# Cross attention with 8-wide heads: 128-row maximum tiles against pairs of 32-row matmuls

**Trace summary.** How to read it: one execution, slowest core, us unless ns; L and a number is a source line. 1 busy time by engine, 2 the same in 40 slices (tenths; PEclk the granted TensorE clock), 3 DMA queues, 4 the chain that set the end, 5 groups by cost and what they waited for, 6 DMA issues and landing times.

```text
span 2254.4 us, 38782 instructions
## 1 busy us (share of the span) xinstructions
PE 2109.3 (94%) x15096; PEld 1489.8 (66%) x15096; DVE 1295.5 (57%) x2372; ACT 1217.9 (54%) x3228; POOL 392.8 (17%) x340
## 2 busy tenths in 40 slices
PE   6999998899899999999998888999999888999998
PEld 4666665555677777777765566666656555666665
DVE  5666761242677777777742465766613546666651
ACT  1466564571566666666643724565650742655654
POOL 5000100031221212211002650101000652001000
PEclk9999999999999999999999988999999988999999
DMA  3324211001000000000001034232100004242210
GB/s 98 84 51 100 52 41 65 26 1 30 21 21 12 19 13 21 11 21 1 1 1 49 1 69 90 51 85 66 41 2 32 1 11 101 51 100 52 64 28 8
DMA packets 21076, 89.92 MB, mean 40 GB/s; under 512 B 5882, under 2 KB 6686, under 8 KB 20510
## 3 DMA queue, kind: packets, MB, share of 16 engines
q1 hardware_dynamic: 20638, 87.25, 15.9%
q0 software_dynamic: 256, 0.19, 0.0%
HBM read 33.33 MB, written 0.41 MB: 15 GB/s over the span
## 4 chain that ended last, share of the span: by engine, by line
PE 76%; DVE 9%; ACT 7%; issue 3%; DMA 3%; SPq 1%; POOL 1%; ACTq 0%; POOLq 0%; DVEq 0%
PE PS L568 10%; PE PS L303 9%; PE PS L1028 9%; PE PS L1046 9%; PE PS L611 9%; PE PS L1013 6%; PE PS L476 5%; DVE mx L669 4%; ACT PT L634 3%; PE PS L507 3%; PE PS L488 3%; PE PS L479 2%; PE PS L327 2%; PE PS L754 2%; ACT Pe L851 1%
## 5 line engine op out<-in xcount | busy, mean ns | idle before, releaser
L669 DVE TENSOR_REDUCE mx<-PS 128x1 f32<-128x482 f32 (+1 forms) x936 | 562.3, 648 | 265.8 <-PE PS L476 169.7
L634 ACT ACTIVATE PT<-PS 128x400 f32<-128x400 f32 (+1 forms) x1152 | 503.5, 517 | 334.4 <-PE PS L568 334.2
L568 PE MATMUL PS<-Qbd,Kcat 128*128 128x400 f32 (+1 forms) x1152 | 403.8, 391 | 20.3 <-ACT PT L634 17.2
L476 PE MATMUL PS<-Kcat,Qbd 128*128 128x482 f32 (+1 forms) x864 | 368.0, 443 | 20.6 <-DMA Kcat<-kl 8.1
L568 PEld LDWEIGHTS PS<-Qbd,Kcat 128*128 128x128 f32 (+1 forms) x1152 | 213.4, 187 | 158.9 <-ACT PT L634 111.5
L1101 DVE TENSOR_REDUCE mx<-PS 128x1 f32<-128x482 f32 (+3 forms) x312 | 205.3, 658 | 151.7 <-PE PS L1028 151.0
L1069 ACT ACTIVATE P<-PS,shift 128x482 f32<-128x482 f32 (+1 forms) x288 | 189.4, 658 | 75.6 <-DVE shift L1105 75.6
L611 PE MATMUL PS<-PT,Vaug 128*32 128x200 f32 (+1 forms) x4608 | 228.9, 339 | 0.0
L1076 ACT ACTIVATE Ph<-PS 128x512 fp32r<-128x512 f32 (+4 forms) x312 | 178.9, 576 | 86.3 <-PE PS L1013 86.1
L1110 DVE TENSOR_TENSOR Pl<-PS,Ph 128x512 fp32r<-128x512 f32 (+4 forms) x312 | 205.4, 660 | 10.2 <-ACT Ph L1076 9.4
L476 PEld LDWEIGHTS PS<-Kcat,Qbd 128*128 128x128 f32 x864 | 164.6, 195 | 66.7 <-issue 23.9
(11 more groups left out here) (156 smaller groups left out, 2923.3 us busy)
## 6 DMA issues: line engine op xcount, KB each, us to landing
Kcat<-kh SPq DMA_DIRECT2D x192, 180.5 KB, 3.8
Kcat<-kl SPq DMA_DIRECT2D x96, 180.5 KB, 5.1
ctxT<-in_ctxT SPq DMA_DIRECT2D x24, 541.5 KB, 4.2
raw<-in_ctxN SPq DMA_DIRECT2D x8, 576.0 KB, 3.7
raw<-in_ctxT SPq DMA_DIRECT2D x8, 541.5 KB, 4.1
WF<-in_wf SPq DMA_DIRECT2D x1, 4096.0 KB, 12.3
W<-in_w SPq DMA_DIRECT2D x1, 2688.0 KB, 8.8
W<-in_w SPq DMA_DIRECT2D x1, 1664.0 KB, 7.0
```

The source lines that it names most:

```text
L476: last = pe.matmul(out, Qbd[r][:, t // 3, q0:q0 + 128], Kcat[r][:, t // 3, part], start=True, stop=True)
L568: pe.matmul(PS[0:TC[c], 4 + k % 3, 0:GQ], Kcat[po][:, g, TO[c]:TO[c] + TC[c]], Qbd[po][:, g, :], start=True, stop=True).then_inc(sem("st8" ...
L634: act.activation(pt_of(c)[0:TC[c], GQ * g:GQ * (g + 1)], PS[0:TC[c], 4 + k % 3, 0:GQ], ACT.Exp, scale=S8).then_inc(sem("exp8"), 1)
L669: dve.tensor_reduce(mx8[0:rows, u // 3, u % 3:u % 3 + 1], PS[0:rows, u % 3, 0:MC[u % 3]], AX.X, ALU.max).then_inc(sem("max_read8"), 1)
```

**Starting point.**

- time, median of 3: 2262.57 us (2259.43 to 2263.18)
- the profiled execution: 2256.24 us, its span 2254.4 us
- PE busy: 2109.3 us (94%)
- DVE busy: 1295.5 us (57%)
- ACT busy: 1217.9 us (54%)
- POOL busy: 392.8 us (17%)
- mean granted TensorE clock: 0.971
- PE on the chain that ended last: 76%

**Task.**

```python
q = h @ q_w + q_b            # (8, 16, 100, 8)
k = enc @ k_w + k_b          # (8, 16, 1444, 8)
v = enc @ v_w + v_b
attn = einsum('bhtd,bhsd->bhts', q, k) * 8 ** -0.5
attn = softmax(where(enc_mask, -inf, attn))      # the mask in block 3 alone
out = einsum('bhts,bhsd->bhtd', attn, v)
```

**Patch.** The rows of a group are laid out anew: head j of a group owns rows 32j to 32j+31 (8 features x 4 parts: two of high keys, one of low keys, and the ones, mask and maximum rows). A maximum score then needs only its head's 32 rows, and a unit is a pair of heads in one key part: two matmuls of 32 rows x 100 columns of weights onto two banks, read by one reduction over both. The 13th tile, its copies and its buffers go. The query weights are reordered on GpSimd, the bias and the loads of the key rows use a partition stride of 4. The loop has 48 steps, a pair on each even one. The weighted sum of a chunk is issued by itself, where two chunks stood together. The maxima use two pairs of banks (0 to 3), and key and value projections, the turned maxima, the sums and the broadcast share banks 4 to 6 with the scores in one rotation. The warm-up matmuls of the first iterations are more.

```diff
-        HEAD = 9
-        KP = [3, 7, 11, 15]
-        VP = [19, 23, 27]
-        TURN = UNITS - HEAD + 3
-        ST_STEPS = 33
-        RECIP = ST_STEPS + 4
+        HEAD = 6
+        STEPS = 2 * PAIRS
+        NEXT = STEPS - 2 * HEAD
+        KP = [2, 5, 8, 11]
+        VP = [18, 21, 24]
+        TURN = NEXT + 2
+        ST_STEPS = 40
+        SUMS, BCAST = ST_STEPS + 4, ST_STEPS + 6
...
+        def bank8(kind, i, k=0):
+            return 4 + ROTA.index((kind, i, k)) % 3
...
-        def pe_unit8(pe, n, u, g, r, first, second):
-            t, k = u // 3, u % 3
-            wait(pe, "max_read8", g, u - 2)
+        def pe_pair8(pe, n, v, g, r, first, second):
+            pair, k, a = v // 3, v % 3, 2 * (v % 2)
+            wait(pe, "max_read8", g, v - 1)
             if first:
-                warm(pe, u % 3, 14 if u == 0 else 1)
-            if second and u % 2:
-                warm(pe, u % 3, 1)
+                warm(pe, a, 14 if v == 0 else 4)
+            if second:
+                warm(pe, a, 2)
...
-            part = slice(482 * k, 482 * k + MC[k])
-            out = PS[0:tile_rows(t), u % 3, 0:MC[k]]
-            if t < QT - 1:
-                q0 = 128 * (t % 3)
-                last = pe.matmul(out, Qbd[r][:, t // 3, q0:q0 + 128], Kcat[r][:, t // 3, part], start=True, stop=True)
-            else:
-                for a in range(4):
-                    last = pe.matmul(out, Qleft[r][:, 64 * a:64 * a + 64], Kcat[r][:, a, part],
-                                     start=(a == 0), stop=(a == 3))
+            for e in range(2):
+                grp, j = pair // 2, 2 * (pair % 2) + e
+                rows = slice(32 * j, 32 * j + 32)
+                last = pe.matmul(PS[0:S, a + e, 0:MC[k]], Qbd[r][rows, grp, S * j:S * j + S],
+                                 Kcat[r][rows, grp, 482 * k:482 * k + MC[k]], start=True, stop=True)
             last.then_inc(sem("smax8"), 1)
...
-                        wait(pe, "exp8", go, k - 2)
-                        pe.matmul(PS[0:TC[c], 4 + k % 3, 0:GQ], Kcat[po][:, g, TO[c]:TO[c] + TC[c]],
+                        bank_read(pe, n, "st", i, k)
+                        pe.matmul(PS[0:TC[c], bank8("st", i, k), 0:GQ], Kcat[po][:, g, TO[c]:TO[c] + TC[c]],
                                   Qbd[po][:, g, :], start=True, stop=True).then_inc(sem("st8"), 1)
-                        if g == 1 and c >= 2 and c % 2 == 0:
-                            pe_pv8(pe, go, po, c - 2)
+                        if g == 3 and c >= 1:
                             pe_pv8(pe, go, po, c - 1)
...
-                for u, g, _ in units(s, gm, gp, pm, pp, prep, mxs):
-                    rows = tile_rows(u // 3)
-                    wait(dve, "smax8", g, u + 1)
-                    dve.tensor_reduce(mx8[0:rows, u // 3, u % 3:u % 3 + 1], PS[0:rows, u % 3, 0:MC[u % 3]], AX.X,
+                for v, g, _ in units(s, gm, gp, pm, pp, prep, mxs):
+                    pair, k, a = v // 3, v % 3, 2 * (v % 2)
+                    wait(dve, "smax8", g, v + 1)
+                    dve.tensor_reduce(mx8[:, 2 * pair:2 * pair + 2, k:k + 1], PS[0:S, a:a + 2, 0:MC[k]], AX.X,
                                       ALU.max).then_inc(sem("max_read8"), 1)
...
-                        sp.dma_start(Kcat[pp][32 * part:32 * part + 32, g, :].bitcast(F32), src[32 * g:32 * g + 32, :].bitcast(F32))\
+                        sp.dma_start(Kcat[pp][part:128:4, g, :].bitcast(F32), src[32 * g:32 * g + 32, :].bitcast(F32))\
```

More of the change, by code:

```diff
@@ L45 @@
 TURNS = 3 * NT + 2
+PAIRS = H // 2 * len(MC)
 BIAS = ["eps", "negsel", "bo0", "b1o1", "b1o2", "l1g1", "l1b1", "l1g2", "l1b2", "l1g3", "l1b3",
@@ L106, in build @@
         ident, meanw, sumrow = cpart("ident", 128), cpart("mean", 128), cpart("sums", 4)
-        mask4, mask16, left4, left16, causal = cpart("mask4", 4), cpart("mask16", 16), cpart("left4", 4, 64), cpart("left16", 16, 64), cpart("causal", S, S)
+        mask16, causal = cpart("mask16", 16), cpart("causal", S, S)
         def self_buffers(tag, scope):
@@ L127, in build @@
         osb = sb("osb", [128, GQ], F32, e8c)
-        Qleft = [sb(f"Qleft{p}", [128, 320], F32R, e8c) for p in range(3)]
         rec = sb("rec", [S, 4, 4], F32, e8c)
-        mx8 = sb("mx8", [128, QT, 3], F32, e8c)
-        nm8 = sb("nm8", [128, QT], F32, e8c)
-        nmleft = sb("nmleft", [64, 4], F32, e8c)
+        mx8 = sb("mx8", [S, H, 3], F32, e8c)
+        nm8 = sb("nm8", [S, H], F32, e8c)
+        own = sb("own", [128, 4], F32, e8c)
         nmTh8 = sb("nmTh8", [4, GQ], F32R, e8c)
@@ L135, in build @@
         PT2 = sb("PT2", [128, 2, HQ], F32, e8c)
+        Wq = PT2[:, 0, 0:512]
         e8c.close()
@@ L183, in build @@
         RATE = dict(
-            ctx_loaded8=16, kcat_loaded=192, mrow_loaded8=32, mask_loaded=16,
+            ctx_loaded8=16, kcat_loaded=192, mrow_loaded8=32, mask_loaded=64,
             ctx_loaded1=16, cn_loaded=16,
-            kproj=4, vproj=3, smax8=UNITS, nmT8=1, st8=4 * NT, pv8=NT, sums8=1, bcast8=1,
+            kproj=4, vproj=3, smax8=PAIRS, nmT8=1, st8=4 * NT, pv8=NT, sums8=1, bcast8=1,
             scored1=UNITS, turned1=TURNS, pv1=TURNS, bcast1=4,
@@ L193, in build @@
             self_exp=4, self_pt=1, self_out64=4,
-            kl_done=4, max_read8=UNITS, nm_ready8=2, nm_high8=1, nm_split8=1, rec8=1, on8=1,
+            kl_done=4, max_read8=PAIRS, nm_ready8=1, nm_high8=1, nm_split8=1, rec8=1, on8=1,
             max_read1=UNITS, shift1=QT, low1=TURNS, sum1=4, rec1=4, on1=4,
             self_masked=4, self_max=4, self_rec=1, self_v=1, self_out8=1,
-            qbd_built=5, ctx_split=2, cn_split=2, q_split=8, xq_copied=1, qs_copied=1, kbd_built=1, self_norm=1)
+            qbd_built=4, ctx_split=2, cn_split=2, q_split=8, xq_copied=1, qs_copied=1, kbd_built=1, self_norm=1)
         OWNER = dict(
@@ L407, in qr_pe @@
         def qr_pe(pe, n, src, first, second):
+            pe.wait_ge(sem("wq_turned"), n + 1)
             for g in range(4):
-                dense(pe, f"qr{n}_{g}", [(wcol(n, "qr", g), src)], first=first, second=second)
+                dense(pe, f"qr{n}_{g}", [(Wq[:, 128 * g:128 * g + 128], src)], first=first, second=second)
                 prep0(pe, n, 3 + g)
@@ new lines, in units, with rota @@
+            if s % 2:
+                return []
+            if s < NEXT:
+                return [(v + HEAD, gm, pm)] if mxs else []
+            return [(v + HEAD - PAIRS, gp, pp)] if prep else []
+        def rota():
+            users = []
+            for i in range(B + 1):
+                prep, mxs, out = i < B - 1, i < B, i >= 1
+                for s in range(STEPS):
+                    users += [("st", i, k) for k in st_of(s) if out]
+                    users += [("key", i, KP.index(s))] if prep and s in KP else []
+                    users += [("value", i, VP.index(s))] if prep and s in VP else []
+                    users += [("turn", i, 0)] if mxs and s == TURN else []
+                    users += [("sums", i, 0)] if out and s == SUMS else []
+                    users += [("bcast", i, 0)] if out and s == BCAST else []
+            return users
@@ new lines, in build, with bank_read @@
+        ROTA = rota()
+        def bank8(kind, i, k=0):
+            return 4 + ROTA.index((kind, i, k)) % 3
+        def bank_read(pe, n, kind, i, k=0):
+            at = ROTA.index((kind, i, k))
+            if at < 3:
+                return
+            user, j, m = ROTA[at - 3]
+            if user == "st":
+                wait(pe, "exp8", B * n + j, m + 1)
+            elif user == "key":
+                wait(pe, "kl_done", 2 + B * n + j, m + 1)
+            elif user == "value":
+                wait(pe, "v_copied", 2 + B * n + j, m + 1 + m // 2)
+            elif user == "turn":
+                wait(pe, "nm_split8", 1 + B * n + j, 1)
+            elif user == "sums":
+                wait(pe, "rec8", B * n + j, 1)
+            else:
+                wait(pe, "on8", B * n + j, 1)
@@ L466, in pe_unit8 @@
+        def pe_pair8(pe, n, v, g, r, first, second):
+            pair, k, a = v // 3, v % 3, 2 * (v % 2)
+            wait(pe, "max_read8", g, v - 1)
+            if first:
+                warm(pe, a, 14 if v == 0 else 4)
+            if second:
+                warm(pe, a, 2)
+            if v == 0:
+                wait(pe, "qbd_built", g, 4)
                 wait(pe, "kcat_loaded", g, 192)
-                if first:
-                    pe.wait_ge(sem("ones_k"), 3 * (n + 1))
-                    pe.wait_ge(sem("mx_set"), n + 1)
@@ L481, in pe_unit8, with key_part @@
-            last.then_inc(sem("smax8"), 1)
+            for e in range(2):
[3 more added lines that the diff above has]
+                                 Kcat[r][rows, grp, 482 * k:482 * k + MC[k]], start=True, stop=True)
+            last.then_inc(sem("smax8"), 1)
+        def key_part(pe, n, k, bank):
+            pe.matmul(PS[:, bank, 0:TH], wcol(n, "k", 0, C + 1), ctxT8[:, TH * k:TH * (k + 1)],
```

(150 more changed lines are left out.)

12 lines of the change are left out of this document (1 added, 11 removed).

**Effect.** The kernel now needs 12.1% more time.

The changed kernel takes 2536.57 us (median; the kernel before, beside it, 2262.01 us): 1.121 times as long, 95% interval 1.119 to 1.123, some 275 us lost. One of its four executions took 2575.2 us at clock 0.863 and stands outside the ratio. The forecast was 2307 us, at most 2400 us.

What follows compares the result with a forecast made beforehand. TensorE was taken to set the pace at 40 us a batch; +1.6 us a batch over 24 batches gave +38 us, and perhaps 7 us over the fills made +45 us in all: 2307 us, range 2205 to 2400.

Steps and rivals of the forecast that it cites:

- two short matmuls might not overlap: Pairs of 32-row matmuls: without overlap, 24 x 0.2 us more a batch, giving about 2420 us; no chance of its own stated.
- TensorE did set the pace: Steady part of the 8-wide attention: TensorE sets the pace, 40 us a batch, and ScalarE waits for its scores.
- A change of array shape: Score matmul ahead of 32-column weighted sums: holds the array 0.34 us where 0.18 us is needed, so 0.16 us an edge.
- 0.57 us was forecast: A pair between full-height score matmuls: about 0.25 us of streaming plus two edges, 0.57 us; 13.7 us a batch.
- VectorE's reduction over a pair: VectorE reading 100 rows of 964 columns: about 1.15 us each, 24 reductions making 27.6 us, below the 40 us batch.
- Weighted sums issued one key chunk at a time: Twelve weighted-sum visits in place of six in a batch: twelve more edges, about 1.9 us.
- a batch grow by 1.6 us: Net per batch: +3.0 us pairs, +1.9 us visits, -1.3 us saved edges, -2 us waits; +38 us over 24 batches.
- give back 2 us of waiting a batch: TensorE's waits for score banks the exponential empties: single chunks feed ScalarE more evenly, returning 2 of 4.6 us a batch.
- The 3.0 us that the pairs: Per batch: 24 pairs at 13.7 us replace the left-over tile and 36 full maxima at some 10.7 us, so +3.0 us.

**Why the prediction was wrong.**

**The cause.** The matmuls of 32 rows in place of 128 brought TensorE's clock down from a mean of 0.971 to 0.880, and all that TensorE did in the 8-wide pipelines while the clock was low became slower with it. The changed kernel takes 2536.6 us against 2262.0 us. With only the height of these matmuls put back to 128 rows it takes 2341.9 us at clock 0.975: 195 of the 275 us. A further 39 us went when the weighted sums were also issued two key chunks at a time, as before the change (2302.5 us); 41 us stay unassigned.

**That it is the clock and not the shape changes.** In the changed kernel itself, batches of identical work take 47.6 us at mean clock 0.89 and 54.6 us at 0.75, some 0.4 us for each microsecond at 1.2 GHz; extrapolated to full clock a batch takes 43.3 us. With full-height matmuls, at full clock and with no shape change at the pairs, it takes 43.4 us. And with the short matmuls left in place, four full-height filler matmuls ahead of each late pair kept all fifteen full batches at 2.4 GHz, 75 us less in these batches, although they are pure added work (the kernel took 2459.9 us); fillers of 32 rows in the same places left the batches at 0.84 to 0.87, and the kernel took 2569.6 us. What in the short matmuls brings the clock down is not shown: the short fillers held the array for less time than the full-height ones, so their height and their time were not told apart.

The Trainium skill, page "TensorE: Matmul & The Clock Gate", section Terms, puts the penalty at the time at the low clock times one minus the clock ratio, 0.5 us per microsecond at half clock. The trace shows 0.38 to 0.42, and the measured figure decides.

**The step that failed.** The prediction summed durations read at the clock of the kernel before and never asked whether the new matmuls would keep that clock. Every term stood for 2.4 GHz; the one missing was some 190 us (609 us at 1.2 GHz in place of 131, at about 0.4 us for each of the 478 us more). The range reached up to 2400 us on the idea that two short matmuls might not overlap, which was the wrong risk: they do overlap, and the pair's two records together span 0.47 us.

**What held.** TensorE did set the pace: it makes 83% of the chain of work that ended last. A change of array shape costs about what was forecast, as long as the clock is high: a score matmul ahead of a pair holds the array for 0.38 us in place of some 0.18 us, and the pair for 0.39 us, so a pair costs about 0.59 us (0.39 and the 0.20 more) where 0.57 us was forecast. The Trainium skill, page "TensorEngine Tiling (Array Packing)", section Tiling Modes, states that changing the tiling mode drains the engine; the trace agrees in that the change costs time, the 0.20 us just named. VectorE's reduction over a pair was put at 1.15 us and took 1155 ns. Weighted sums issued one key chunk at a time, twelve runs of them among the scores in place of six, were put at 1.9 us a batch; with full-height pairs and at full clock they took 43.4 - 41.5 = 1.9 us.

**Which terms were mis-sized at full clock.** The prediction had a batch grow by 1.6 us; by extrapolation it grew by about 3.1 us. The guess that weighted sums of single chunks give back 2 us of waiting a batch did not come true as a gain: with full-height pairs and single chunks the weight loads of the scores wait 9.3 us in 200 us for the exponential, where they waited 22.8 us before. But they also wait 12.0 us for the reads of the key and value projections, which now share three PSUM banks in turn with the scores. The 3.0 us that the pairs, with their shape changes, were to cost more than the tiles they replace do not show either: with full-height pairs, which need no such changes, the batch took 43.4 us, as long as the extrapolation gives with them. Why, no run told.

**What to carry to other kernels.**

When a change makes matmuls shorter in rows, the sum by durations holds only if the granted clock holds: read the clock by stretch in the new trace before anything else, and compare stretches of equal work at different clocks to get the price of a microsecond at the low level. Two small matmuls side by side saved nothing here: a pair cost about 0.59 us with its change of shape, and the same pair at full height 0.44 us from its start to the next, while a fallen clock is paid by all the work around it. Widening the operands over zero rows is a quick test of whether the clock is the cause. Adding full-height work is another, but read the clock stretch by stretch: here it held the clock in the full batches, while a fill with full-height warm-up matmuls beside its pairs ran at 1.2 GHz for 75 us.

**What the runs showed of the hardware that was not expected.**

- The same program stretch may run at either clock: the fill of the first and third pipeline took 109.4 and 110.8 us at 0.66 and 0.65, and that of the second 84.7 us at 0.94, with nearly the same instructions. In the first, eight records of full-height warm-up matmuls stood beside each of the first pairs, and yet the clock stayed at 1.2 GHz for 75.1 us, with TensorE busy for 75.08 us of them. Why this fill differs from the second is not shown.

```profile
40.60:115.70 75.10, 75.08 (x265) 51.06 (x266) 42.09 (x41) 7.73 (x17) 5.60 (x7) 0.50 0.15 39
...
41.27 2.05 PE L328 MATMUL PS<-const 128*128 128x112 f32 x8
43.25 0.72 PE L514 MATMUL PS<-Kcat,Qbd 32*100 32x482 f32 x2
```

- A TensorE that shows 96% busy (45.75 of 47.6 us) can still spend 10 us of them at 1.2 GHz; with full-height pairs the share is 96% too (41.56 of 43.4 us), all at 2.4 GHz. The busy share of the page does not tell the two apart.
- Pure added work made a kernel faster, 2536.6 to 2459.9 us: with full-height fillers ahead of the late pairs the full batches, 777 us together in the changed kernel, took 702 us, all at 2.4 GHz.
